# A stack of four graph layers on one core: the update gate kept in PSUM, the reset state's low half on GpSimd, the inner norm in two VectorE passes, maxima taken negated

**Profiler page.** The page is one execution under the profiler, slowest core; times in us unless marked ns, Lnnn a source line. Parts: engine busy times, 40 slices in busy tenths (PEclk is TensorE's granted clock), DMA queues, the critical chain, the costliest instruction groups (busy, mean ns, idle before and its releaser), DMA issues.

```text
span 1551.7 us, 36559 instructions
## 1 busy us (share of the span) xinstructions
PE 1439.8 (93%) x14753; PEld 1229.3 (79%) x14753; DVE 1190.5 (77%) x2670; ACT 1107.3 (71%) x2645; POOL 773.0 (50%) x1170
## 2 busy tenths in 40 slices
PE   3989999999999999999999999999999999999883
PEld 3778878888888888888888888888888888888762
DVE  4776888777778877787877788787887787777773
ACT  3676677777777777777777777777777777777662
POOL 0185446455555444556544455544455554455531
PEclk8999999999999999999999999999999999999996
DMA  4000000000000000000000000000000000000000
GB/s 154 2 29 2 8 15 8 8 8 15 22 15 15 15 8 2 22 15 15 15 8 8 2 29 8 15 15 22 1 8 15 22 8 15 6 4 9 1 1 27
DMA packets 22905, 24.03 MB, mean 15 GB/s; under 512 B 2896, under 2 KB 21584, under 8 KB 22736
## 3 DMA queue, kind: packets, MB, share of 16 engines
q1 hardware_dynamic: 22736, 21.70, 4.4%
HBM read 13.31 MB, written 8.39 MB: 14 GB/s over the span
## 4 chain that ended last, share of the span: by engine, by line
PE 77%; DVE 9%; ACT 8%; POOL 2%; issue 1%; SPq 1%; DMA 0%; ACTq 0%; POOLq 0%; DVEq 0%
PE ps L607 28%; PE ps L615 15%; PE ps L588 7%; PE ps L598 4%; PE ps L688 3%; PE ps L766 3%; PE ps L677 2%; PE ps L802 2%; POOL fT_lo L539 2%; PE ps L725 2%; PE ps L842 1%; PE ps L877 1%; DVE state L1264 1%; PE ps L666 1%; PE ps L700 1%
## 5 line engine op out<-in xcount | busy, mean ns | idle before, releaser
L607 PE MATMUL ps<-aT_hi,wt_hi 128*128 128x256 f16 x1152 | 267.5, 273 | 1.2 <-ACT aT_hi L994 0.7
L607 PE MATMUL ps<-aT_hi,wt_lo 128*128 128x256 f16 x1152 | 267.0, 273 | 0.0
L555 POOL TENSOR_TENSOR var_eps<-mean_var,eps 128x2 f32<-128x2 f32 x160 | 46.1, 288 | 255.4 <-DVE mean_var L1191 252.1
L615 PE MATMUL ps<-aT_lo,wt_hi 128*128 128x256 f16 x1152 | 172.9, 273 | 0.0
L539 POOL TENSOR_TENSOR fT_lo<-state,fT_hi 128x512 f16<-128x512 f32 x64 | 84.4, 1319 | 144.1 <-ACT fT_hi L1025 144.1
L546 POOL TENSOR_SCALAR gates<-gates 128x512 f32<-128x512 f32 x96 | 61.2, 638 | 186.1 <-ACT gates L1011 163.9
L969 ACT ACTIVATE gates<-ps,neg_max 128x128 f32<-128x128 f32 x512 | 138.5, 386 | 15.8 <-DVE neg_max L1213 15.2
L1253 DVE SCALAR_TENSOR_TENSOR state<-gates,state 128x512 f32<-128x512 f32 x96 | 70.9, 739 | 75.9 <-ACT gates L1000 74.9
L607 PEld LDWEIGHTS ps<-aT_hi,wt_hi 128*128 128x128 f16 x1152 | 112.6, 98 | 18.7 <-ACT aT_hi L994 1.6
L549 POOL TENSOR_TENSOR gates<-gates,state 128x512 f32<-128x512 f32 x96 | 122.8, 1279 | 8.0
L607 PE MATMUL ps<-fT_hi,wt_hi 128*128 128x256 f16 x512 | 123.0, 279 | 2.5 <-ACT fT_hi L936 0.9
(11 more groups left out here) (217 smaller groups left out, 4792.2 us busy)
## 6 DMA issues: line engine op xcount, KB each, us to landing
x_in<-in_x_dram SPq DMA_DIRECT2D x32, 256.0 KB, 3.0
out_dram<-gates SPq DMA_DIRECT2D x32, 256.0 KB, 2.2
gates<-in_L_gnn_w_w_dram SPq DMA_DIRECT2D x3, 512.0 KB, 4.5
state<-in_L_gnn_u_w_dram SPq DMA_DIRECT2D x2, 256.0 KB, 6.2
gates<-in_L_gnn_w_qkv_dram SPq DMA_DIRECT2D x1, 384.0 KB, 6.6
state<-in_L_gnn_w_qkv_dram SPq DMA_DIRECT2D x1, 384.0 KB, 6.8
state<-in_L_gnn_Wv_dram SPq DMA_DIRECT2D x1, 256.0 KB, 6.5
state<-in_L_gnn_Wq_dram SPq DMA_DIRECT2D x1, 256.0 KB, 6.8
```

The lines of the kernel that those rows point to most:

```text
L607: nc.tensor.matmul(chunked(bank(g, b))[:, c, :], w(k, c), f_hi[:, k, :], start=start and c == 0 and k == 0 and n == 0, stop=False, skip_gr ...
L615: last = nc.tensor.matmul(chunked(bank(g, b))[:, c, :], w_hi(k, c), f_lo[:, k, :], start=False, stop=stop and k == KC - 1, skip_group_chec ...
```

**Starting point.**

| | before |
|---|---|
| time, median of 3 | 1557.99 us |
| profiled execution: its own time / its span | 1553.71 us / 1551.7 us |
| TensorE matmul, busy | 1439.8 us (93%), 14753 instructions |
| TensorE weight load, busy | 1229.3 us (79%) |
| VectorE, busy | 1190.5 us (77%), 2670 instructions |
| ScalarE, busy | 1107.3 us (71%), 2645 instructions |
| GpSimd, busy | 773.0 us (50%), 1170 instructions |
| chain that ended last | PE 77%, DVE 9%, ACT 8%, POOL 2% |

**Computes.**

```python
# 1: masked attention, 8 heads, with a norm of its own inside
attn = softmax(where(adj == 0, -inf, q @ k.T * hd ** -0.5))
o = (attn @ v) @ w_proj + b_proj
x = layernorm(x + o + (o - mean(o)) * rsqrt(var(o) + eps) * ln_gamma + ln_beta)
# 2: gated update, three steps
h = x
for _ in range(3):
    a = adj @ h; av = concat([a, a])
    z = sigmoid(av @ w3.T + w3_b + h @ u3.T + u3_b)
    r = sigmoid(av @ w4.T + w4_b + h @ u3.T + u3_b)
    hv = tanh(av @ w5.T + w5_b + (r * h) @ u5.T + u5_b)
    h = (1 - z) * h + z * hv
x = layernorm(x + h)
# 3: graph attention
f = x @ W
att = softmax(leaky_relu(f @ a1 + (f @ a2).T, 0.2) * adj)
x = layernorm(x + elu(att @ f + beta * f))
# 4: relation layer
rel = adj.T * (q @ k.T); rel = rel / norm(rel, axis=2)
out = layernorm(x + rel @ v)
```

**Change tried.**

- Gated update: the tanh of the update gate is written back to its PSUM bank, not to SBUF. The kept part, (tanh - 1) x state, is one VectorE pass (before: two GpSimd passes). The blend's first pass works in PSUM, and its second follows in the same turn. The reset state's low half moves from VectorE to GpSimd.
- Inner norm: GpSimd adds one row (projection bias plus norm shift) to x early, in place. VectorE makes the residual from PSUM, then (o - mean) x gamma, and then times rstd plus the residual; GpSimd makes only var + eps and its power. ScalarE's pass and GpSimd's four passes go; the step `add_norm` goes.
- The softmax scale is applied to the queries, and both row maxima are taken with `negate=True`, without a second operation.
- ELU: ScalarE makes relu(-x) and the exponential of its negative, into PSUM; VectorE's clip goes. The sloped edges lie in PSUM.
- All five strings of TURNS are new.

```diff
             def project(g, trip, _n):            # VectorE
...
+                dve.wait_ge(xb_done[g], xb_done.at(g, trip, 1))
+                v.scalar_tensor_tensor(temp2[g], bank(g, 0).rearrange("p (i d) -> p i d", i=GR), 1.0 / WS,
+                                       x_in[g][:, :, :], ALU.mult, ALU.add).then_inc(xo_done[g], 1)
                 dve.wait_ge(proj_done[g], proj_done.at(g, trip, 1))
                 moments(g, INNER, trip)
-            def add_norm(g, trip, _n):
+                dve.wait_ge(moment[g], moment.at(g, trip, 2 * INNER + 2))
+                for i in range(GR):
+                    last = v.scalar_tensor_tensor(temp[g][:, i, :], resid[g][:, i, :], mean_var[g][:, i, 0:1],
+                                                  gamma_row[:, :], ALU.subtract, ALU.mult)
+                last.then_inc(inner_part[g], 1)
+            def rescale(g, trip, _n):
+                dve.wait_ge(inner_part[g], inner_part.at(g, trip, 1))
+                dve.wait_ge(rstd_done[g], rstd_done.at(g, trip, INNER + 1))
+                for i in range(GR):
+                    last = v.scalar_tensor_tensor(resid[g][:, i, :], temp[g][:, i, :], rstd[g][:, i:i + 1],
+                                                  temp2[g][:, i, :], ALU.mult, ALU.add)
+                last.then_inc(inner_done[g], 1)
                 dve.wait_ge(inner_done[g], inner_done.at(g, trip, 1))
                 moments(g, AFTER0, trip)
...
-            def reset_parts(g, trip, t):         # VectorE
-                dve.wait_ge(rh_hid[g], rh_hid.at(g, trip, t + 1))
-                v.tensor_tensor(whole(rh_lo[g]), flat(rh[g]), whole(rh_hi[g]), ALU.subtract) \
-                    .then_inc(rh_lod[g], 1)
+            def update_gate(g, trip, t):         # VectorE
+                dve.wait_ge(z_done[g], z_done.at(g, trip, t + 1))
+                v.scalar_tensor_tensor(flat(tr[g]), bank(g, 0), 1.0, flat(hT[g]), ALU.subtract, ALU.mult) \
+                    .then_inc(kept_done[g], 1)
             def blend(g, trip, t):
                 dve.wait_ge(hv_done[g], hv_done.at(g, trip, t + 1))
-                v.scalar_tensor_tensor(flat(rh[g]), flat(tz[g]), 1.0, flat(rh[g]), ALU.add, ALU.mult) \
+                v.scalar_tensor_tensor(bank(g, 0), bank(g, 0), 1.0, flat(rh[g]), ALU.add, ALU.mult) \
                     .then_inc(h_step[g], 1)
-                yield
+                dve.wait_ge(kept_done[g], kept_done.at(g, trip, t + 1))
                 dve.wait_ge(h_step[g], h_step.at(g, trip, 2 * t + 1))
-                dve.wait_ge(kept_done[g], kept_done.at(g, trip, t + 1))
-                v.scalar_tensor_tensor(flat(hT[g]), flat(rh[g]), float(2 ** t), flat(tr[g]), ALU.mult, ALU.subtract) \
+                v.scalar_tensor_tensor(flat(hT[g]), bank(g, 0), float(2 ** t), flat(tr[g]), ALU.mult, ALU.subtract) \
...
-            def update_gate(g, trip, t):         # GpSimd
-                pool.wait_ge(rh_done[g], rh_done.at(g, trip, t + 1))
-                pool.wait_ge(z_done[g], z_done.at(g, trip, t + 1))
-                nc.gpsimd.tensor_scalar(flat(tr[g]), flat(tz[g]), -1.0, 1.0, ALU.add, ALU.mult) \
-                    .then_inc(less_done[g], 1)
-                pool.wait_ge(less_done[g], less_done.at(g, trip, t + 1))
-                nc.gpsimd.tensor_tensor(flat(tr[g]), flat(tr[g]), flat(hT[g]), ALU.mult).then_inc(kept_done[g], 1)
+            def reset_parts(g, trip, t):         # GpSimd
+                pool.wait_ge(rh_hid[g], rh_hid.at(g, trip, t + 1))
+                nc.gpsimd.tensor_tensor(rh_lo[g][:, :, :], rh[g], rh_hi[g][:, :, :], ALU.subtract) \
+                    .then_inc(rh_lod[g], 1)
...
-                v.tensor_reduce(row_max[g][:, :], both_banks(g).rearrange("p b (q m) -> p (b q) m", q=4),
-                                AX_X, ALU.max).then_inc(max_step[g], 1)
-                dve.wait_ge(max_step[g], max_step.at(g, trip, 2 * i + 1))
-                v.tensor_scalar(neg_max[g][:, :], row_max[g][:, :], -SCALE, None, ALU.mult).then_inc(max_step[g], 1)
+                v.tensor_reduce(neg_max[g][:, :], both_banks(g).rearrange("p b (q m) -> p (b q) m", q=4),
+                                AX_X, ALU.max, negate=True).then_inc(max_done[g], 1)
```

More of the change, by code:

```diff
@@ L48 @@
[L48 to L57, removed]
@@ new lines @@
+        "10110001030021132013111220213001113321011120120023122223210332003021202211020021330312011020022303121310"
+        "31303001023111322103200030331100132331332132033000130011132103000122301312120100322200121300002322000231"
+        "03200111021120220023101113230120223321110333110221101310333113120131222113132233113021222003102033311320"
+        "00221332202102100212302323302233312302330202022011231103330211130203230132331100123313332132033000100111"
+        "33210300021230132011210032220031210300022200023310201101020122210032101112330120232312110333110122311130"
@@ new lines @@
+        "33101310123212211313232311032122200310203331132000221303222201021200312303322233322310233000222011231103"
+        "33210121303203013233110032313132313023300010011133210300022130132112100032220031120003022230023001201101"
+        "02010202121230111332012023231211033311022131011330311312103221211321323311032122200310033321310002213232"
+        "10222100221030232330223333212032003022201132110333112013300223103233110013133233213203030013010113210300"
+        "01223021101210303222003110020302220032013020111002101222002130111233012232131210033311022131101333101312"
@@ new lines @@
+        "10322211131233231130212220031020333113020012233201222100220032132330223323123023300022201123110333211010"
+        "33022130323311001313233321320330001003111321030002213021131021003222003112030002220032300120110102021122"
+        "00231011132301321122321003331012231111333011130120312212132132331130212220031203330311000212233202201202"
+        "20113023233220332332103230002221012311033321012103302303123311003133132321320330001030111321030002123011"
+        "32120010322200301102003222003203102000111201200221123011133201220233121103331102213111303311031021312121"
@@ new lines @@
+        "23133223113021222003102033321310200213032212022020031123233023233322102330002220113211303312113200302301"
+        "32331100132133233132033000100111331203000221301131220001322200310120002232003203012000111201212200321011"
+        "13320311221232100333110221310113033113112032112213123233110321222003100333211300023132222212212132323322"
+        "332323313222231131213333323122332311333232233333322232332332333233233333",
+    "DVE":
+        "00100210311020120201123100320210230110121312201230320302012013000110013200103120131201320130130020120212"
+        "10230210201013211010310022031230100310211320001230310230113212320311103132001121032102320130201233202032"
+        "31022210020311223021321303012131230310310301323321131022031330230102130232110012021320300323021201230131"
+        "20103201323103011223123201113031320013121021023230102012303223023022120102031122321032310301213123310031"
+        "03023131321310220331302301021302312012001213203020301322012310312010230132310301132212320113103132001121"
+        "03212032031020122330230230122020120311223210313203012131230130301301233312131022033130302101230231101220"
+        "02130320012303220123101302103201323103011232123201131031320011213021023230102012320323203102221002031122"
+        "32103213030121312330013031012331321310220133302301012302130212100213032020303122012310013210320132310301"
+        "12231232011310313200121310212032301200123230203232012210020311223120321303012131230013310303123312131022"
+        "03313203010123203120121020132030201303220123100132103201323103011232123201131031320011230121203230102012"
+        "30232302302120201203112232013231031021312300313013013231321310220313302301021302312102100213023200310322"
+        "01231103201032013231030113221232011130313200112130202132031020122303230230212201020311320212323103012131"
+        "230301310301323321131022033130230101232131212123233232121321332132323123223233322332333332332333",
@@ new lines @@
+    "ACT":
+        "03120001101020212311020032230111010202230303012010100110202103200101201310003010201121100210132012201011"
+        "03203231220032011122102012131001330120202132103310022311203203011230313221331003021303112033302100311320"
+        "02120300230203023201210132102230100103021102203113231001013103113132321203123130121021132210331220031210"
+        "10212200323302213213030302132222321031021320323011323132231310030210113230332010303113200212030330220302"
+        "00212110321022003101300211022031132310100133110131323212032130311211023212102331020312102102120233003221"
+        "32310320301232213013022213203210313231233211300302101133203320103031132002120303032020320021210132010202"
+        "01313210010220311332100101313101331232210312330112110123221033210203112101202203203322013231033001223222"
+        "31031021230232310132313321132003021301132032013003312100321203303002200230212101321020210030103211023210"
```

(47 more changed lines are left out.)

152 lines of the change are left out of this document (50 added, 102 removed).

**Predicted.** The prediction took TensorE to bound the kernel, with only its idle time to win. Blend wait -12, inner norm -4 and the reset state's low half +2 summed to -14 us, giving 1544 us, range 1526 to 1562.

**Outcome.** Change in run time: -3.1%.

| | before | after |
|---|---|---|
| time, median | 1557.86 us (4 runs beside those of after) | 1508.3 us (4 runs, 1505.57 to 1510.94) |
| ratio after / before | | 0.9686, 95% interval 0.9663 to 0.9708 |
| profiled execution: its own time / its span | 1553.71 us / 1551.7 us | 1510.94 us / 1509.1 us |

A forecast was written before the change was run, and what follows sets the result against it.

The forecast's parts named there:

- TensorE bounds the kernel, so only its idle time of 111.9 us can be won: Whole kernel: matmuls stay as they are, so the change can only take TensorE's idle time, about 111.9 us.
- Half of the 25.3 us that the state's transposes waited for the end of the blend comes back: -12: Gated update: a shorter blend returns about half of TensorE's 25.3 us in 27 waits, -12 us.
- The inner norm's shorter chain: -4: Inner norm: without a ScalarE pass and GpSimd's 1324 and 1386 ns, chain some 3 us shorter per trip, -4 us.
- The gain of the inner norm would lie at the end: Inner norm: its shorter chain counts mostly where the groups run dry at the end; part of the -4 us.
- VectorE's busy time hardly moves: VectorE: reset state's low half (66.9 us) leaves, the kept part comes in, negated maxima remove two small operations.
- The reset state's low half is slower on GpSimd: +2: Gated update: low half takes about 1319 ns on GpSimd instead of 697, mostly under the high half's matmuls, +2 us.
- The rival by which half of the difference would show in each of the 96 steps: Low half queues behind other groups' GpSimd passes: half of 0.62 us per step, +30 less 14, 1574 us; slower overall: 0.25.

**Why the prediction was right in direction and wrong in size.**

**Main cause.** The gain is that of the new operations in an order fitted to them, and most of it is the gated update; the largest piece of that which was measured is that VectorE's passes over the gate no longer wait for GpSimd's (22.2 us come back when they read SBUF again). With turns fitted in the same way (strings found by one search that starts from the strings of before) the old operations took 1560.3 us, with the new gated update alone 1526.8 (33.5 less), and with all the new operations 1514.4 (12.4 less again). The change's own turns give the last 6.1 us, to 1508.3.

**What in the gated update does it.** The update gate's place in PSUM is the largest piece that was measured by itself. With nothing else changed but the gate and the blend's intermediate put into SBUF, the kernel took 1530.5 us in place of 1508.3, 22.2 us more. The three VectorE passes that then read two SBUF operands took 872, 751 and 724 ns in the mean in place of 692, 685 and 697, at unchanged medians of about 690. The long ones among them waited for a GpSimd pass that had begun before them. Of all VectorE passes, those over a quarter above the median of their line were 57 in the kernel before, with 33 us above it in all; 2 with 1.3 us in the changed kernel; and 40 with 28 us with the gate back in SBUF. All but one of them overlap a GpSimd pass of over 0.4 us. With one operand in PSUM no pass of these took over 700 ns. The Trainium skill, page "SBUF — State Buffer", section "Who interferes with whom", states this rule (two SBUF inputs contend with GpSimd's reads, one outside the two-port modes does not), and these runs agree. Part of the 22.2 us may be misfit, since the turns had been fitted to the short passes, and ScalarE's tanh took 2.8 us more in all when it wrote to SBUF. What the rest of the gated update gave (the kept part as one VectorE pass for two of GpSimd, both blend passes in one turn, the low half on GpSimd) was not taken apart.

**Step by step.**

- *TensorE bounds the kernel, so only its idle time of 111.9 us can be won.* Mostly right: 33.5 of the span's 42.6 us are idle time, which falls to 78.4 us. The other 9.1 us are TensorE's busy time for the same matmuls, 1439.8 to 1430.7. That term was not foreseen. The traces point to what it is: TensorE's matmuls come to a stop 215 times before and 154 times after. In a running stream a matmul that takes 273 ns is followed by the next after 109, so the end of each lies under the next. The last one before a stop has no next one, and its end counts as busy by itself. An estimate from the two traces, summed over the stops, gives 38.7 us of such ends before and 29.4 after, 9.3 less.
- *Half of the 25.3 us that the state's transposes waited for the end of the blend comes back: -12.* This is the step that failed, in size and in what it left out. The gated update was priced at 10 us (12 less 2 for the reset state's low half) and gave 33.5 with turns fitted alike. The named wait itself fell by 21.8 us, to 3.5, and no row had stood behind the half. The forecast counted steps and turns that leave, which did leave; that VectorE's and GpSimd's passes hold each other up had no term in its sum. With the gate and the blend back in SBUF and every step and turn kept, 22.2 us came back. The sign stood in the trace before: the blend's passes had medians of 691 and 692 ns and longest ones of 1752 and 1671.
- *The inner norm's shorter chain: -4.* Too small for its group; alone it was not measured. The inner norm, the maxima, the query scale and the ELU together gave 12.0 us on the old operations and 12.4 on top of the gated update, with turns fitted alike. The forecast put no price on the last three, and how the 12 us divide among the four was not measured. Two pointers: the multiplication behind the row maximum, which the change removes, took 398 ns in the mean and 172 at its median, also held up by GpSimd (26 of 64 were long, each beside a GpSimd pass); and TensorE's wait for the values' low half fell from 5.5 to 0.4 us.
- *The gain of the inner norm would lie at the end.* Taken over the whole change, the idle time from 1400 us on fell by 6.0 us and that from 40 to 1400 us by 27.7. The steady part gave most.
- *VectorE's busy time hardly moves.* Right in the number, 1190.5 to 1198.4 us, but partly by luck. The balance named the reset state's low half, the kept part and the maxima. It left out the inner norm's three new passes, which add 79 us, and against them ELU's clip (15 us) and the hold-ups (33 us before, 1.3 after).
- *The reset state's low half is slower on GpSimd: +2.* Small, as forecast: it took 1162 ns there against 697 on VectorE, and TensorE waits 0.2 us for it in all; no run moved it alone. The rival by which half of the difference would show in each of the 96 steps, to 1574 us, did not come about. The estimate of 1319 ns, from a like pass, was itself the mean of a row with hold-ups (median 1160, longest 1613); that pass fell to 1159 ns in the kernel after.
- *The turns.* The forecast put no price on them. Fitted anew for the old operations they brought nothing (1560.3 us against 1556.6 before), but without them the operations are worth less than nothing. The new operations in the old order took 1622.4 us; the gated update alone in it 1592.5 and the rest alone 1635.5; and the old gated update in the new order 1610.8.

**Open.** A better order for the old operations may exist; the fit reckoned with medians, which leave hold-ups out, and is not shown to be the best. In the four kernels just named, whose operations ran in turns made for others, where the new steps were put is a choice, and part of their loss may be that choice's. Each fitted time is that of one order. The 6.1 us between the fitted order and the change's own was not looked into.

**What to carry to other kernels.**

Read the shortest, the median and the longest duration of a VectorE pass and not its mean alone: where they spread, and the long ones lie beside GpSimd's passes, the row holds a wait, and moving one operand to PSUM may take it away (22.2 us of 1530.5 here). In a kernel whose engines run in a fixed order, price an operation with the order fitted alike with and without it: in an order made for other operations, a change that was worth 45.9 us lost 66.

**What the runs showed of the hardware that was not expected.**

- A VectorE pass of 128x512 fp32 values with both operands in SBUF that began 0.11 us after a GpSimd pass took 1.60 us, where its median is 0.69. The extra 0.91 us is the 1.05 us that were left of GpSimd's pass, less 0.14. So it was with all 40 such passes of that kernel that took over 0.8 us and all 30 of the kernel before: the extra was what was left of the GpSimd pass, less 0.14 to 0.15 us. They waited, and were not slowed to a share.
- Who began first decided. Of such passes 41 in the kernel before and 36 in the one with the gate in SBUF began before the GpSimd pass that they overlap, and none of these took over 0.8 us. Of the 51 and 50 that began after it, 30 and 40 did.
- The hold-up hits tiny operations as hard. A multiplication of 128x8 values took 0.74 us in place of 0.17, and ended within 0.03 us of the GpSimd pass beside it.
- It goes both ways. GpSimd's product for the kept part took 1262 ns at the least and up to 1838 in the kernel before. Its mean was 1279 ns there, and 1458 where the old gated update ran in the new turns, while the two blend passes on VectorE rose from 751 and 717 to 902 and 829 ns.
- A pass with one operand in PSUM is no shorter than one with both in SBUF (medians of 688 to 699 ns in the kernel after, against 691 to 693 with the gate in SBUF), so PSUM gave steadiness here, not speed.
